# Order of work in a fused attention and FP4 feed-forward kernel: the DMA queue's steps, TensorE's loop, and the last tiles

## The chip, the cores and the metric

The kernel runs on one core of a Trainium2 chip. The metric is the time of one execution in microseconds of device time; lower is better. Before the change three runs took 539.43, 540.95 and 541.79 us, a median of 540.95 us.

## What is computed

The input x has 32 sequences of 128 tokens with 512 features, and each has a context of 128 tokens. Cut to what matters:

```python
# attention in each token: 16 heads of 32 features attend to one another ("bshd,bsgd->bshg")
Q = layernorm(x) @ Wq.T + bq ; K = ctx @ Wk.T + bk ; V = ctx @ Wv.T + bv
score  = einsum("bshd,bsgd->bshg", Q, K)       # 16 x 16 for each token
attn   = einsum("bshg,bsgd->bshd", softmax(score), V)
x = x + tanh(g_xattn) * (attn @ Wo.T + bo)
# feed forward with FP4 values (blocks of 16, FP8 scales) on both sides
y = layernorm(x)
bs = fp8(block_amax(y) / (6 * scale)) ; yq = round_e2m1(y / (bs * scale))
x = x + tanh(g_ffn) * ((yq * bs) @ (wq * ws).T * output_scale + bias)
```

## The kernel before, in words

One tile is one sequence: 128 tokens by 512 features. There are 32 tiles, 0 to 31 (LAST is 31). Every engine has its program written out by hand, with semaphores between them; nothing reorders it, so the order of the calls in each engine's block is the order of the work.

What one tile needs, in the names of the code (line numbers are those of the profile):

- SP (the DMA queue) loads the context, the transposed input and the residual rows: load_c (L172), load_x (L167), load_r (L177), 256 KB each. R is a ring of RING buffers.
- TensorE (PE) multiplies for K, Q and V (project, L1247 to L1249: each product is split into high and low parts, three matrix products for each of four slices, 12 in all). DVE and POOL turn K and Q and add biases. K is spread block-diagonally by four DMAs (spread_K, L213, KBD<-KA). V goes to DRAM (send_v, L186) and comes back in another layout (fetch_v, L192, VV<-v_scratch).
- PE forms the scores (L1310). DVE, ACT and POOL make the softmax; DVE turns it into PT, and spread_P (L203, PBD<-PT) spreads it with four DMAs. PE's attend (L1323) uses PBD and VV.
- ACT copies the result out (keep_o, L572, oS). SP writes it to DRAM (send_o, L219, o_scratch<-oS) and reads it back turned, once it has landed, with four DMAs (fetch_o, L226, oT<-o_scratch). ACT and POOL split it (high_o L579, low_o L406), and PE runs project_o. DVE adds it to the residual (attended, L900).
- The FP4 chain follows: layer norm (DVE, then ACT with eight small steps, newton2), normalise2 (ACT L601), block_max (DVE L915), block_scales (POOL, L392 to L402), over_scale, scaled, steps_of_y, add_steps, subtract_steps, clamp_low, clamp_high and dequantise (DVE and ACT in turn, in one bank of PSUM, b_Y), transpose_xdq (PE L1241), dequantised_T (ACT L629), feed_forward (PE L1356), output (DVE L936), store (SP L231).

In the steady part iteration i of PE's loop does project_o(i-2), attend(i-1), feed_forward(i-4), scores(i), project_Q(i+1), project_K(i+2), transpose_xdq(i-3), project_V(i+2). SP's iteration i follows attend(i-1), since its send_o(i-1), the last step of the iteration before, waits for keep_o. The queue's steps from one send_o to the next are

```python
send_v(i); load_r(i + 2); load_c(i + 3); store(i - 4)
fetch_o(i - 1)     # waits until send_o(i-1) has landed
fetch_v(i); spread_K(i + 1); spread_P(i); load_x(i + 4); send_o(i)
```

The last tiles are written out behind the loops. There PE fills gaps with small products whose results nobody reads (warm). For tile 31 the trip of the attention result through DRAM is replaced by transposes (last_heads_T L890, transpose_last_o).

Of the kernel before, what the change touches and what calls it, by code (L numbers as in the profile page):

```python
# [23 lines left out]
def build(nc, x, x_T, ctx_T, g_xattn, g_ffn, WqT, bq, WkT, bk, WvT, bv, WoT, bo, Wf, bf, x_scale, out):  # L24
# [9 lines left out]
    RING = 7  # L34
# [5 lines left out]
    with ExitStack() as stack:  # L40
# [46 lines left out]
        blk = sb("blk", [P, 8, NB])  # L87
        cq = sb("cq", [P, D])
# [61 lines left out]
        def per_token(ap):  # L150
            return ap.unsqueeze(1).to_broadcast([P, QD, H])

# [10 lines left out]
        def _(sp):  # L163
# [84 lines left out]

            load_half(0, 0, wraw[1], WkT)
            load_half(1, 0, wraw[0], WqT)  # L250
            load_c(0)
            load_x(0)
            load_half(0, 1, wraw[1], WkT)
            load_half(1, 1, wraw[0], WqT)
            load_r(0)
            load_half(2, 0, wraw[2], WvT)
            load_c(1)
            load_qk_bias()
            load_x(1)
            load_r(1)  # L260
            load_half(2, 1, wraw[2], WvT)
            load_f(0)
            load_f(1)
            load_c(2)
            load_rows(bvB, bv, bv_in)
            spread_K(0)
            load_o(0)
            load_r(2)
            load_c(3)
            send_v(0)  # L270
            load_x(2)
            load_o(1)
            spread_K(1)
            load_r(3)
            fetch_v(0)
            send_v(1)
            spread_P(0)
            load_rows(gbf, bf, gbf_in)
            load_x(3)
            load_rows(gbo, bo, gbo_in)  # L280
            send_o(0)
            load_c(4)
# [4 lines left out]
            spread_P(1)  # L287
            load_x(5)
            send_o(1)
# [12 lines left out]
            send_v(LAST - 3)  # L302
            load_r(LAST - 1)
            load_c(LAST)
            store(LAST - 7)
            fetch_o(LAST - 4)
            fetch_v(LAST - 3)
            spread_K(LAST - 2)
            spread_P(LAST - 3)
            send_o(LAST - 3)  # L310
            send_v(LAST - 2)
            load_r(LAST)
            store(LAST - 6)
            fetch_o(LAST - 3)
            fetch_v(LAST - 2)
            spread_K(LAST - 1)
            spread_P(LAST - 2)
            send_o(LAST - 2)
            send_v(LAST - 1)
            store(LAST - 5)  # L320
            fetch_o(LAST - 2)
            fetch_v(LAST - 1)
            spread_K(LAST)
            spread_P(LAST - 1)
            send_o(LAST - 1)
            send_v(LAST)
            fetch_o(LAST - 1)
            fetch_v(LAST)
            spread_P(LAST)
# [10 lines left out]
        def _(pool):  # L340
# [46 lines left out]
            def block_scales(t):  # L387
                def b(k):
                    return blk[:, k, :]
# [8 lines left out]
                if valid(t - 1):  # L398
                    pool.wait_ge(xdq_ok, t)
# [35 lines left out]

            zero_K()
            low_w(0, 0, wraw[1])
            low_ctx(0)
            zero_P()
            low_x(0)  # L440
            low_ctx(1)
            low_w(2, 0, wraw[2])
            bias_K(0)
            low_w(2, 1, wraw[2])
            low_x(1)
            bias_Q(0)
            low_ctx(2)
            bias_K(1)
            weight_scales()
            normalise_P(0)  # L450
            low_w(3, 0, wraw[0])
            low_x(2)
            bias_Q(1)
            bias_K(2)
            low_ctx(3)
            low_w(3, 1, wraw[0])
            normalise_P(1)
            low_x(3)
            low_o(0)
            bias_Q(2)  # L460
            residual(0)
            bias_K(3)
            low_ctx(4)
            low_x(4)
            for i in range(2, LAST - 2):
# [8 lines left out]
                residual2(i - 2)  # L474
            normalise_P(LAST - 2)
            block_scales(LAST - 4)
            low_o(LAST - 3)
            residual(LAST - 3)
            bias_Q(LAST - 1)
            bias_K(LAST)  # L480
            residual2(LAST - 4)
            normalise_P(LAST - 1)
            block_scales(LAST - 3)
            low_o(LAST - 2)
            residual(LAST - 2)
            bias_Q(LAST)
            residual2(LAST - 3)
            block_scales(LAST - 2)
            normalise_P(LAST)
            low_o(LAST - 1)  # L490
            residual2(LAST - 2)
            residual(LAST - 1)
            residual(LAST)
            block_scales(LAST - 1)
            residual2(LAST - 1)
# [4 lines left out]
        def _(act):  # L500
# [93 lines left out]
            def normalise2(t):  # L594
                w, s = ln2, t % 2
                act.wait_ge(ln2_r, 8 * t + 8)
                if valid(t - 1):
                    act.wait_ge(xdq_ok, t)
                else:
                    act.wait_ge(wlow_ok, 2)  # L600
                act.activation(b_Y[:, :], R[:, t % RING, :], ACT.Identity, bias=w[:, s, 11:12],  # L601
                               scale=w[:, s, 12:13]).then_inc(xh2_ok, 1)

            def steps_of_y(t):
                act.wait_ge(y_ok, t + 1)
                if valid(t - 1):
                    act.wait_ge(r_ok, t)
                act.activation(cq[:, :], b_Y[:, :], ACT.Abs, scale=A4).then_inc(cq_ok, 1)

            def clamp_low(t):  # L610
                act.wait_ge(r_ok, t + 1)
                act.activation(b_Y[:, :], b_Y[:, :], ACT.Relu, bias=F4_MAX).then_inc(low_ok, 1)  # L612

            def clamp_high(t):
                act.wait_ge(low_ok, t + 1)
                act.activation(b_Y[:, :], b_Y[:, :], ACT.Relu, bias=2 * F4_MAX, scale=-1.0).then_inc(cl_ok, 1)
# [876 lines left out]
```

## Time and profile before

| | before |
|---|---|
| median of 3 runs | 540.95 us (539.43 to 541.79) |
| the profiled execution, its own time | 537.56 us |
| its span in the profile | 535.8 us |
| PE busy | 499.4 us, 93% |
| DVE busy | 422.9 us, 79% |
| POOL busy | 387.6 us, 72% |
| ACT busy | 342.6 us, 64% |
| DMA: mean of 16 engines on the SP queue | 61.6% of the span |
| chain that ended last | PE 39%, SP's queue 31%, DMA 13%, ACT 5%, issue 5% |
| PE idle at 480 to 500 us | 6.0 of 20 us |

All times in the trace count from the start of the span. A row of a timeline gives the start, the length, the engine, the line and the operation; a merged row has the number of instructions behind an x. A row of the chain of waits gives start, length and what the end of the program depended on there. "SPq" is the issuing of a DMA by SP, "DMA a<-b" the transfer until it has landed.

### The profile page before, as it was taken

Reading aid. Unit: us, or ns where it says so; the run is one execution under the profiler, and the core shown is the slowest. Engines: PE = TensorE matmul, PEld = TensorE weight load, DVE = VectorE, ACT = ScalarE, POOL = GpSimd, SP = SyncE. Lnnn points to the kernel's source line nnn. Section 1 sums busy time; section 2 is a strip of 40 time slices with the busy share of each in tenths; the row PEclk is TensorE's granted clock in tenths of the full one; section 3 lists DMA queues with packets and bytes.
Section 4 is the critical chain, followed back from the end, with each engine's and each line's share of the span. In section 5 each row is a group of like instructions: output and inputs, shape, how many; then the busy total and the mean of one; then the engine's idle time right before and its main releaser. Section 6 shows DMA issues by size and latency. Waiting matters only on the chain.

```text
span 535.8 us, 11602 instructions
## 1 busy us (share of the span) xinstructions
PE 499.4 (93%) x3931; PEld 366.1 (68%) x3962; DVE 422.9 (79%) x755; ACT 342.6 (64%) x859; POOL 387.6 (72%) x431
## 2 busy tenths in 40 slices
PE   7899999999999999999999999999999999997785
PEld 2677777677777677667776777777777777774441
DVE  1799988778788888778888788888888888886663
ACT  3567876666677666566776666666677766655342
POOL 7887787887777777877777777887777778755530
PEclk9999999999999999999999999999999999998897
DMA  7776656666666666667676666667776766554311
GB/s 271 255 207 176 173 160 180 155 162 174 182 188 187 182 176 171 143 155 184 185 192 181 177 183 159 176 172 167 196 182 184 191 184 186 141 132 108 77 39 40
DMA packets 126347, 90.19 MB, mean 168 GB/s; under 512 B 76112, under 2 KB 91984, under 8 KB 126288
## 3 DMA queue, kind: packets, MB, share of 16 engines
q1 hardware_dynamic: 125760, 89.32, 61.6%
q8 instruction: 32, 0.52, 0.4%
q14 instruction: 27, 0.22, 0.1%
q10 hardware_dynamic: 528, 0.13, 0.1%
HBM read 47.73 MB, written 24.90 MB: 136 GB/s over the span
## 4 chain that ended last, share of the span: by engine, by line
PE 39%; SPq 31%; DMA 13%; ACT 5%; issue 5%; POOL 4%; DVE 3%; ACTq 0%; DVEq 0%; POOLq 0%
SPq L213 10%; PE bank L1247 9%; PE bank L1249 8%; PE bank L1248 8%; DMA PBD<-PT 8%; SPq L226 6%; PE bank L1323 6%; SPq L203 6%; PE bank L1356 3%; PE bank L1310 2%; ACT oS L572 2%; DMA o_scratch<-oS 2%; SPq L186 2%; DMA wraw<-in_L_xattn_Wq 2%; SPq L231 1%
## 5 line engine op out<-in xcount | busy, mean ns | idle before, releaser
L372 POOL TENSOR_TENSOR probs<-probs,srec 128x512 f32<-128x512 f32 x32 | 33.6, 1049 | 79.0 <-DVE srec L879 79.0
L612 ACT ACTIVATE bank<-bank 128x512 f32<-128x512 f32 x32 | 18.6, 582 | 81.0 <-DVE bank L957 81.0
L854 DVE STREAM_TRANSPOSE KA<-bank 128x512 f32<-128x512 f32 x32 | 34.5, 1078 | 36.2 <-DMA KBD<-KA 34.2
L1247 PE MATMUL bank<-WTh_o,oTh 128*128 128x512 f32 x128 | 51.9, 406 | 4.2 <-POOL oTl L406 3.6
L1247 PE MATMUL bank<-WTh_q,xTh 128*128 128x512 f32 x128 | 53.9, 421 | 0.2 <-DVE WTl_q L813 0.2
L1247 PE MATMUL bank<-WTh_v,cTh 128*128 128x512 f32 x128 | 52.9, 413 | 0.0
L1247 PE MATMUL bank<-WTh_k,cTh 128*128 128x512 f32 x128 | 51.0, 398 | 1.2 <-DVE KA L854 1.2
L1249 PE MATMUL bank<-WTh_o,oTl 128*128 128x512 f32 x128 | 50.9, 397 | 0.0
L1248 PE MATMUL bank<-WTl_o,oTh 128*128 128x512 f32 x128 | 50.8, 397 | 0.0
L1248 PE MATMUL bank<-WTl_k,cTh 128*128 128x512 f32 x128 | 50.6, 396 | 0.0
L1249 PE MATMUL bank<-WTh_q,xTl 128*128 128x512 f32 x128 | 50.6, 395 | 0.0
L1248 PE MATMUL bank<-WTl_q,xTh 128*128 128x512 f32 x128 | 50.6, 395 | 0.0
L1249 PE MATMUL bank<-WTh_k,cTl 128*128 128x512 f32 x128 | 50.6, 395 | 0.0
L1249 PE MATMUL bank<-WTh_v,cTl 128*128 128x512 f32 x128 | 50.6, 395 | 0.0
L1248 PE MATMUL bank<-WTl_v,cTh 128*128 128x512 f32 x128 | 50.5, 395 | 0.0
L406 POOL TENSOR_TENSOR oTl<-oT,oTh 128x512 fp32r<-128x512 f32 x31 | 40.7, 1311 | 11.3 <-ACT oTh L579 11.1
L385 POOL TENSOR_TENSOR R<-R,gbf 128x512 f32<-128x512 f32 x32 | 42.0, 1311 | 6.9 <-ACT bank L601 6.9
L363 POOL TENSOR_TENSOR QA<-QA,bqA 128x512 f32<-128x512 f32 x32 | 41.6, 1299 | 3.2 <-DVE QA L860 3.2
L353 POOL TENSOR_TENSOR cTl<-cin,cTh 128x512 fp32r<-128x512 f32 x32 | 41.5, 1298 | 2.5 <-ACT cTh L520 2.5
L359 POOL TENSOR_TENSOR KA<-KA,bkA 128x512 f32<-128x512 f32 x32 | 42.2, 1319 | 1.2 <-DVE KA L854 1.1
L1323 PE MATMUL bank<-PBD,VV 128*32 128x128 f32 x1024 | 34.9, 277 | 8.4 <-DMA PBD<-PT 8.1
L368 POOL TENSOR_TENSOR xTl<-xin,xTh 128x512 fp32r<-128x512 f32 x32 | 42.1, 1315 | 0.0
(140 smaller groups left out, 1365.1 us busy)
## 6 DMA issues: line engine op xcount, KB each, us to landing
cin<-in_ctx SPq DMA_DIRECT2D x32, 256.0 KB, 3.5
xin<-in_x_T SPq DMA_DIRECT2D x32, 256.0 KB, 3.0
R<-in_x SPq DMA_DIRECT2D x32, 256.0 KB, 3.1
KBD<-KA SPq DMA_DIRECT2D x128, 64.0 KB, 2.4
v_scratch<-vN SPq DMA_DIRECT2D x32, 256.0 KB, 2.5
VV<-v_scratch SPq DMA_DIRECT2D x32, 256.0 KB, 4.2
out<-R SPq DMA_DIRECT2D x32, 256.0 KB, 3.7
PBD<-PT SPq DMA_DIRECT2D x126, 64.0 KB, 2.0
```

Of the source, the lines that this page charges most:

```text
L213: sp.dma_start(KBD[q, j, :], KA[q, :]).then_inc(kbd_in, 16)
L353: pool.tensor_tensor(cTl[:, s, :], cin[:, s, :], cTh[:, s, :].bitcast(F32), ALU.subtract).then_inc(cT_lo, 1)
L359: pool.tensor_tensor(tokens(KA[:, :]), tokens(KA[:, :]), per_token(bkA[:, :]), ALU.add).then_inc(Kb_ok, 1)
L363: pool.tensor_tensor(tokens(QA[:, :]), tokens(QA[:, :]), per_token(bqA[:, :]), ALU.add).then_inc(Qb_ok, 1)
L368: pool.tensor_tensor(xTl[:, s, :], xin[:, s, :], xTh[:, s, :].bitcast(F32), ALU.subtract).then_inc(xT_lo, 1)
L385: pool.tensor_tensor(R[:, t % RING, :], R[:, t % RING, :], gbf[:, :], ALU.add).then_inc(x1b_ok, 1)
L406: pool.tensor_tensor(by_quadrant(oTl[:, :]), oT[:, :].rearrange("p (j k v) -> p j k v", j=NQ, k=KC), by_quadrant(oTh[:, :].bitcast(F32)), ...
L854: dve.transpose(by_token(KA[:, :]), heads(b_K[:, :])).then_inc(KA_ok, 1)
L1247: pe.matmul(bank[:, :], h_, WTh[i][:, k, :], start=(k == 0), stop=False)
L1248: pe.matmul(bank[:, :], h_, WTl[i][:, k, :], start=False, stop=False)
L1249: last = pe.matmul(bank[:, :], l_, WTh[i][:, k, :], start=False, stop=(k == KC - 1))
L1323: last = pe.matmul(b_PV[QD * j:QD * j + QD, P * pi:P * pi + P], VV[:, t % 2, HD * q:HD * q + HD], PBD[:, :, PAIR * b:PAIR * b + PAIR], sta ...
```

## The change

1. SP's steps have a new order. From one send_o to the next they are now send_o(i-1), fetch_o(i-1), spread_K(i+1), send_v(i+1), spread_P(i), fetch_v(i+1), store(i-4), load_r(i+3), load_c(i+4), load_x(i+4). The ring R grows from 7 to 8 buffers.
2. In PE's loop feed_forward(i-4) stands ahead of attend(i-1).
3. The FP4 chains of the last three tiles use two banks in turn (b_K is free by then), two halves of blk and cq, and weaker waits.
4. The loops end earlier, and the start and the last five tiles of every engine are written out in another order; the numbers of warm products differ.

```diff
-    RING = 7
+    RING = 8
-        blk = sb("blk", [P, 8, NB])
-        cq = sb("cq", [P, D])
+        blk = sb("blk", [P, 2, 8, NB])
+        cq = sb("cq", [P, 2, D])
+        def bank_Y(t):
+            return b_K if t in (LAST - 2, LAST) else b_Y
+        def apart(t):
+            return t >= LAST - 2
...
             for i in range(2, LAST - 3):
-                send_v(i)
-                load_r(i + 2)
-                load_c(i + 3)
+                send_o(i - 1)
+                fetch_o(i - 1)
+                spread_K(i + 1)
+                send_v(i + 1)
+                spread_P(i)
+                fetch_v(i + 1)
                 if i >= 4:
                     store(i - 4)
-                fetch_o(i - 1)
-                fetch_v(i)
-                spread_K(i + 1)
-                spread_P(i)
+                load_r(i + 3)
+                load_c(i + 4)
                 load_x(i + 4)
-                send_o(i)
...
-                if valid(t - 1):
-                    pool.wait_ge(xdq_ok, t)
+                if valid(t - 2):
+                    pool.wait_ge(xdq_ok, t - 1)
...
-                if valid(t - 1):
+                if t == 0:
+                    act.wait_ge(wlow_ok, 2)
+                elif apart(t):
+                    act.wait_ge(xdq_ok, t - 1)
+                    act.wait_ge(KA_ok, NT)
+                else:
                     act.wait_ge(xdq_ok, t)
...
-            for i in range(4, LAST - 1):
+            for i in range(4, LAST - 3):
                 project_o(i - 2)
+                feed_forward(i - 4)
                 attend(i - 1)
-                feed_forward(i - 4)
                 scores(i)
...
+            project_o(LAST - 5)
+            scores(LAST - 3)
+            attend(LAST - 4)
+            project_Q(LAST - 2)
+            project_K(LAST - 1)
+            feed_forward(LAST - 7)
+            project_V(LAST - 1)
+            project_Q(LAST - 1)
+            scores(LAST - 2)
+            attend(LAST - 3)
+            project_o(LAST - 4)
+            project_K(LAST)
+            transpose_xdq(LAST - 6)
+            project_V(LAST)
             attend(LAST - 2)
...
```

SP, one turn of its loop before. KBD<-KA is spread_K, PBD<-PT spread_P, VV fetch_v, and R, cin and xin are the loads:

```order
L219 DMA o_scratch<-oS 128x512
L186 DMA v_scratch<-vN 128x512
L177 DMA R<-in_x 128x512
L172 DMA cin<-in_ctx 128x512
L231 DMA out<-R 128x512
L226 DMA oT<-o_scratch 32x4x128 x4
L192 DMA VV<-v_scratch 128x16x32
L213 DMA KBD<-KA 32x512 x4
L203 DMA PBD<-PT 32x512 x4
L167 DMA xin<-in_x_T 128x512
```

And one turn of the same loop after the change:

```order
L225 DMA o_scratch<-oS 128x512
L232 DMA oT<-o_scratch 32x4x128 x4
L219 DMA KBD<-KA 32x512 x4
L192 DMA v_scratch<-vN 128x512
L209 DMA PBD<-PT 32x512 x4
L198 DMA VV<-v_scratch 128x16x32
L237 DMA out<-R 128x512
L183 DMA R<-in_x 128x512
L178 DMA cin<-in_ctx 128x512
L173 DMA xin<-in_x_T 128x512
```

The same ten steps stand in both. fetch_o has moved right behind send_o, and fetch_v, the store and the three loads stand between spread_P and the next send_o.

PE in its loop before: the end of project_o, attend, feed_forward, scores and the start of project_Q.

```order
L1249 MATMUL bank<-WTh_o,oTl 128x512
L1323 MATMUL bank<-PBD,VV 32x128 x16
L1356 MATMUL bank<-WfT,xdT 128x512 x4
L1310 MATMUL bank<-KBD,QA 32x128 x16
L1247 MATMUL bank<-WTh_q,xTh 128x512
```

The same place after:

```order
L1325 MATMUL bank<-WTh_o,oTl 128x512
L1432 MATMUL bank<-WfT,xdT 128x512 x4
L1399 MATMUL bank<-PBD,VV 32x128 x16
L1386 MATMUL bank<-KBD,QA 32x128 x16
L1323 MATMUL bank<-WTh_q,xTh 128x512
```

feed_forward has moved between project_o and attend.

DVE at the end, before: over_scale(31), scaled(31), the two steps of tile 31, output(30) and dequantise(31).

```order
L944 RECIPROCAL blk<-blk 128x32
L948 TENSOR_TENSOR bank<-bank,blk 128x512
L952 SCALAR_TENSOR_TENSOR bank<-cq,bank 128x512
L957 SCALAR_TENSOR_TENSOR bank<-cq,bank 128x512
L936 SCALAR_TENSOR_TENSOR R<-bank,oscale,R 128x512
L964 SCALAR_TENSOR_TENSOR xdq<-bank,blk 128x512
```

After, from add_steps(30) to dequantise(31):

```order
L984 SCALAR_TENSOR_TENSOR bank<-cq,bank 128x512
L976 RECIPROCAL blk<-blk 128x32
L989 SCALAR_TENSOR_TENSOR bank<-cq,bank 128x512
L980 TENSOR_TENSOR bank<-bank,blk 128x512
L968 SCALAR_TENSOR_TENSOR R<-bank,oscale,R 128x512
L996 SCALAR_TENSOR_TENSOR xdq<-bank,blk 128x512
L984 SCALAR_TENSOR_TENSOR bank<-cq,bank 128x512
L989 SCALAR_TENSOR_TENSOR bank<-cq,bank 128x512
L968 SCALAR_TENSOR_TENSOR R<-bank,oscale,R 128x512
L996 SCALAR_TENSOR_TENSOR xdq<-bank,blk 128x512
```

The steps of tile 30, output(29) and dequantise(30) now stand inside tile 31's chain; before they were ahead of it.

## Rows read from the trace of the kernel before

**Rows 1.** The page, part 1: busy us, share of the span and instructions.

```profile
PE 499.4 (93%) x3931; PEld 366.1 (68%) x3962; DVE 422.9 (79%) x755; ACT 342.6 (64%) x859; POOL 387.6 (72%) x431
```

**Rows 2.** Chain of waits, whole span: attend(3), attend(18), attend(19), attend(26).

```profile
86.85 1.12 PE bank L1323 x32
...
314.13 1.01 PE bank L1323 x32
...
328.75 1.01 PE bank L1323 x32
...
431.21 1.06 PE bank L1323 x32
```

**Rows 3.** Chain of waits at 238 to 254 us.

```profile
238.98 1.12 PE bank L1323 x32
...
240.13 0.61 ACT oS L572
...
240.75 0.33 SPq L219
...
243.15 0.38 SPq L226
...
250.82 3.18 DMA PBD<-PT
```

**Rows 4.** The page, part 6: DMA, count, KB each, median us from issue to landing.

```profile
R<-in_x SPq DMA_DIRECT2D x32, 256.0 KB, 3.1
...
v_scratch<-vN SPq DMA_DIRECT2D x32, 256.0 KB, 2.5
...
out<-R SPq DMA_DIRECT2D x32, 256.0 KB, 3.7
PBD<-PT SPq DMA_DIRECT2D x126, 64.0 KB, 2.0
o_scratch<-oS SPq DMA_DIRECT2D x31, 256.0 KB, 2.0
```

**Rows 5.** Timeline of SP's queue at 315 to 318 us.

```profile
315.83 0.33 SPq L219 DMA_DIRECT2D o_scratch<-oS  x1
...
317.68 0.45 SPq L231 DMA_DIRECT2D out<-R  x1
```

**Rows 6.** SP's queue at 47 to 52 us, and fetch_v's landings at 40 to 90 us.

```profile
47.62 1.75 SPq L226 DMA_DIRECT2D oT<-o_scratch  x4
49.47 2.41 SPq L213 DMA_DIRECT2D KBD<-KA  x4
...
DMA to landing us min/median/max: 3.8/3.9/3.9
```

**Rows 7.** Timeline at 248 to 251 us: low_o(14) and the start of project_o(14).

```profile
248.36 1.30 POOL L406 TENSOR_TENSOR oTl<-oT,oTh 128x512 fp32r<-128x512 f32 x1
...
250.76 0.39 PE L1247 MATMUL bank<-WTh_o,oTh 128*128 128x512 f32 x1
```

**Rows 8.** PE's waits at 0 to 90 us: total, times, longest.

```profile
PE bank L1323 <- DMA PBD<-PT: 2.6, 4, 1.3
...
PE bank L1247 <- DVE KA L854: 1.2, 1, 1.2
PE bank L1275 <- DVE wdiag L984: 0.6, 1, 0.6
```

**Rows 9.** Timelines at the end: feed_forward(27), scores(31), attend(31), last_heads_T, attended(31).

```profile
485.69 1.49 PE L1356 MATMUL bank<-WfT,xdT 128*128 128x512 bf16 x3 [3.86 <-ACT xdT L629]
...
491.44 1.06 PE L1310 MATMUL bank<-KBD,QA 128*32 128x128 f32 x32
...
504.89 1.41 PE L1323 MATMUL bank<-PBD,VV 128*32 128x128 f32 x32
...
508.62 0.70 DVE L890 STREAM_TRANSPOSE oS<-bank 128x512 f32<-128x512 f32 x1
...
514.62 0.75 DVE L900 SCALAR_TENSOR_TENSOR R<-bank,tg,R 128x512 f32<-128x512 f32 x1 [0.89 <-PE bank L1249]
```

More of the change, by code:

```diff
@@ new lines, in _ @@
+            ln1_var(LAST - 1)
+            dequantise(LAST - 6)
+            output(LAST - 7)
+            block_max(LAST - 5)
+            scores_max(LAST - 2)
+            less_max(LAST - 2)
+            Q_T(LAST - 1)
+            exp_sum(LAST - 2)
+            over_sum(LAST - 2)
+            over_scale(LAST - 5)
+            scaled(LAST - 5)
+            ln1_mean(LAST)
+            P_T(LAST - 2)
+            attended(LAST - 4)
+            ln2_stats(LAST - 4)
+            ln2_mean(LAST - 4)
@@ L1173, in _ @@
+            ln2_var(LAST - 4)
+            add_steps(LAST - 5)
+            subtract_steps(LAST - 5)
+            K_T(LAST)
             ln1_var(LAST)
-            ln2_stats(LAST - 3)
-            ln2_mean(LAST - 3)
-            ln2_var(LAST - 3)
-            output(LAST - 5)
+            dequantise(LAST - 5)
             scores_max(LAST - 1)
+            V_out(LAST)
+            block_max(LAST - 4)
             less_max(LAST - 1)
-            dequantise(LAST - 4)
+            output(LAST - 6)
@@ L1181, in _ @@
             exp_sum(LAST - 1)
             over_sum(LAST - 1)
+            over_scale(LAST - 4)
+            P_T(LAST - 1)
+            scaled(LAST - 4)
+            attended(LAST - 3)
+            add_steps(LAST - 4)
+            ln2_stats(LAST - 3)
+            subtract_steps(LAST - 4)
+            Q_T(LAST)
+            ln2_mean(LAST - 3)
+            attended(LAST - 2)
+            ln2_var(LAST - 3)
+            dequantise(LAST - 4)
+            ln2_stats(LAST - 2)
+            scores_max(LAST)
@@ L1192, in _ @@
-            ln2_stats(LAST - 2)
-            ln2_mean(LAST - 2)
-            ln2_var(LAST - 2)
-            scores_max(LAST)
-            less_max(LAST)
-            dequantise(LAST - 3)
-            output(LAST - 4)
-            block_max(LAST - 2)
-            exp_sum(LAST)
-            over_sum(LAST)
+            attended(LAST - 1)
             over_scale(LAST - 2)
+            last_heads_T()
             scaled(LAST - 2)
-            P_T(LAST)
-            add_steps(LAST - 2)
-            subtract_steps(LAST - 2)
@@ L1207, in _ @@
-            dequantise(LAST - 2)
-            attended(LAST - 1)
             ln2_stats(LAST - 1)
+            last_low_o()
             ln2_mean(LAST - 1)
             ln2_var(LAST - 1)
-            output(LAST - 3)
-            last_heads_T()
+            add_steps(LAST - 2)
+            dequantise(LAST - 3)
+            subtract_steps(LAST - 2)
+            attended(LAST)
             block_max(LAST - 1)
-            last_low_o()
-            over_scale(LAST - 1)
-            scaled(LAST - 1)
@@ L1218, in _ @@
-            attended(LAST)
-            add_steps(LAST - 1)
-            subtract_steps(LAST - 1)
             ln2_stats(LAST)
@@ L1223, in _ @@
             ln2_var(LAST)
+            dequantise(LAST - 2)
+            over_scale(LAST - 1)
+            scaled(LAST - 1)
+            output(LAST - 3)
+            block_max(LAST)
+            last_scales()
+            add_steps(LAST - 1)
+            over_scale(LAST)
+            subtract_steps(LAST - 1)
+            scaled(LAST)
             output(LAST - 2)
             dequantise(LAST - 1)
-            block_max(LAST)
-            last_scales()
-            over_scale(LAST)
-            scaled(LAST)
             add_steps(LAST)
```

452 lines of the change are left out of this document (250 added, 202 removed).

## The prediction, made before the result was known

> **What bounds the kernel now.** I read the busy shares first [rows 1]: PE is busy 93% of the span, so a change can take away PE's waits and little else. Then I followed attend from tile to tile in the chain of waits [rows 2]. From attend(18) to attend(19) it is 14.62 us (328.75 - 314.13), and the chain between them is PE alone: that is PE's own work for a tile, the floor of the period. From attend(3) to attend(26) it is 344.36 us, 14.97 a tile. So 23 x 0.35 = 8 us of the steady part are waits.
>
> Which wait it is stands in the chain at 238 us [rows 3]. It does not run over PE's products but over one loop of SP's queue: attend starts at 238.98, keep_o at 240.13, send_o is issued at 240.75, fetch_o at 243.15, the last spread_P at 250.82, and that lands 3.18 us later, at 254.0, where the next attend can start. The loop takes 15.0 us, 0.4 over the floor. Here attend waits for PBD, and the ten steps of the queue are what is long.
>
> Three places can win: this loop, the start, and the last tiles, where PE has gaps.
>
> **The start.** Until 90 us PE waited 1.2 us for K's transpose (project_K(1) stood right behind project_K(0)), 0.6 for wdiag, and 1.3 at the worst attend [rows 8]. The new order puts project_Q(0) and project_V(0) between the first two K products, and scores(1) ahead of attend(0), so these three, 3.1 us, are covered. Against that, the second half of Wk is now loaded seventh instead of fifth; two more 512 KB transfers ahead of it make it late. I put 0.8 us on that, since Q's half comes earlier and the queue of DVE work is the same. Sum: -2.3 us (between -3.1 and +1).
>
> **The loop of SP.** The PBD path gets shorter: of the steps between send_o and spread_P the store, two loads and fetch_v are gone. But fetch_o now stands directly behind send_o and waits for its landing. Before, four steps were issued in that time (243.15 - 240.75 = 2.40 us [rows 3]) and the landing took 2.0 [rows 4], so it was hidden. Call L the time from send_o to the start of fetch_o. There are now three loops that can set the period:
>
> - PE's own work, 14.62.
> - attend, keep_o and the issue of send_o, 1.77 from attend's start [rows 3], then L, then fetch_o's four issues and landing, high_o (0.65, a copy like keep_o's) and low_o, then project_o and feed_forward. Before, low_o(14) ended at 249.66, and project_o(14) began at 250.76, 1.1 later [rows 7]. Turning PE's order takes about 0.9 of this slack, since feed_forward now stands in the path from project_o to attend. Without transfers in between, fetch_o to low_o's end is 1.5 + 2.0 + 0.65 + 1.35 = 5.5, project_o and feed_forward 3.7: the loop is L + 11.05. At 2.05 it is harmless; it reaches 14.62 at L = 3.6.
> - The queue itself, and this I take to be the one that decides. Behind spread_P there now come fetch_v, store and three loads, and the next send_o is sixth in this line. From fetch_o's start to fetch_v's issue SP needs 1.85 for fetch_o, 2.45 for spread_K [rows 6], 0.45 for send_v (the spacing of single issues in rows 5) and 2.5 for spread_P (four issues like spread_K's), 7.25 in all. fetch_v lands 3.85 later with four spreads ahead of it [rows 6]. How fast the rest follows is in the burst of before: send_o at 315.83 lands after 2.0, the store, fourth behind it, is issued 1.85 later and lands after 3.7 [rows 4, 5]. That is 3.55 us for four transfers of 256 KB, 0.89 each, though they were issued 0.46 apart: they land one after another. I take 0.84, because the landings at single tiles were a little denser. Store, three loads and send_o make 4.2 us. So from one landing of send_o to the next it takes D = 7.25 + 3.85 + 4.2 = 15.3 us.
>
> D does not count as long as send_o comes late enough to find the line empty. At a period of 14.62 it doesn't: L grows by 0.68 a tile until the second loop holds PE back, which is at L = 15.3 - 11.05 = 4.25. From then on the period is 15.3. Over 23 tiles this is 23 x (15.3 - 14.97) = +7.6 us, less the growth of L once, 2.2: +5.4 us. Turning PE's order gains nothing here, since attend then waits behind project_o and not for PBD. The bounds: at best the floor, 23 x (14.62 - 14.97) = -8; at worst a D of 16, if transfers are as slow as the last spread of rows 3, 3.18 instead of 2.0 [rows 4].
>
> The Trainium skill, "DMA: Bandwidth & Descriptors", section on queues, rings and completion order, states that a semaphore increment of a DMA lands only after every earlier write from the same DMA engine. The landings in rows 4 and 5 agree: each comes after those issued before it. The same page's section on the anatomy of one DMA fits 2.0 us plus bytes / 436 GB/s; by an estimate from it five transfers of 256 KB follow each other in 3.0 us instead of 4.2, D would be 14.1, and PE's floor would set the period, which is the first rival below. Rows 4 and 5 show 0.89 us for each instead of 0.6.
>
> **The last tiles.** project_o(26) began about at 443 (attend(26) at 431.21 [rows 2], a period more, less its own 2.8 us), and scores(31) ended at 492.5 [rows 9]: 49.5 us, with the same eleven projections in both kernels. PE's work in it is about 43.7 us (eleven projections of 2.8, the rest in attend, scores and feed_forward); feed_forward(27) waited 3.86 for xdT [rows 9], and what came behind it ran slower (it took 1.49 itself). In the new order the attention steps run ahead of the feed forward, with only one wait left, for PBD(30), of some 1.5 us. I get 44.5: -5.0 us. From scores(31) to attended(31) it was 22.1 us (514.62 - 492.5). There attend(31) ended at 506.3 and last_heads_T began 2.3 us later, because output(28) was ahead of it on DVE and waited for its feed forward; the softmax stood behind POOL's block_scales(29), about 1 us, and attend(31) took 1.41 instead of 1.1, as PE had idled ahead of it. The new order takes output out of the way and leaves one block_scales ahead: I count 17.3, of which 1.5 for a faster PE ahead of attend(31): -4.8. From attended(31) to the end it was 21.2. With two banks tile 31 need not wait for tile 30, but DVE now does add_steps, subtract_steps and dequantise of tile 30 and output(29) inside tile 31's chain: +1.3. Five warm products instead of nine ahead of the last transposes: -1.6. For handovers between engines that I did not count, some 25 at 0.04: +1.1. Sum: -9.0 us (between -12 and -3).
>
> **Sum.** -2.3 + 5.4 - 9.0 = -5.9 us. The profiled execution of 537.56 becomes 531.7 (span 535.8 to 529.9). The median of the runs was 3.4 above the profiled one; on it I forecast 535.0 us.
>
> **Rivals.**
>
> - *The queue's loop doesn't bind.* If transfers that are queued together follow each other at 0.7 us or less, D is under 14.62 and the steady part runs at PE's floor, say 14.65: 23 x -0.32 = -7.4. With the other terms -18.7, so 522 us. For it: attend(18) to attend(19) show that SP's work fits into 14.62. Against it: rows 4 and 5.
> - *The same loop, but slow, and the change loses.* In rows 3 the last spread took 3.18 instead of 2.0: there are stretches in which transfers are slow. Before, only the part between send_o and spread_P met them; now every transfer is in the loop. At D = 15.9: 23 x 0.93 = 21.4, less 2.8 for L's growth, -11.3 for both ends: +7.3, 548 us. It decides where 23 (D - 14.97), less L's growth of D - 13.1, reaches 11.3: from D = 15.6 on.
> - *The end doesn't pay.* If the attention of tiles 29 and 30 waits for project_o and the PBD spreads as before, the end gives 3 instead of 9.0: 541 us, no difference that can be measured. Against it: the gap ahead of feed_forward(27) goes in any case.
>
> **How the numbers follow.** What a measurement of this kernel can tell from no change is about 0.5%, 2.7 us: under 538.2 is faster, over 543.7 slower. Forecast 0.45, first rival 0.25, second 0.18, third 0.12. Faster: 0.37 of the forecast, 0.25, 0 and 0.02, together 0.64. Same: 0.06, 0, 0.02, 0.08, together 0.16. Slower: 0.02, 0, 0.16, 0.02, together 0.20. The range reaches from just below the first rival to just below the second: 520 to 547. The forecast's own range is 529 to 541.
>
> **What would show it.** Right: attend to attend is 15.1 to 15.5 us in the steady part, PE waits ahead of project_o for low_o and no longer ahead of attend for PBD, and SP's fetch_o waits over 1 us for o_scratch at each tile, with o_scratch landing after 3.5 to 4.5 us. The first rival: periods of 14.6 and o_scratch still at 2 to 3. The second: periods near 16, DMA engines less busy than 62%. The end is right if scores(31) to attended(31) takes under 19 us, and last_heads_T starts with the end of attend(31). The forecast fails if loads that stand ahead of send_o in the queue don't hold up its landing; then everything is up to the start and the end.

## The result, and the profile after the change

The change made the kernel slower. After: 556.38 us (median of 4 runs, 555.38 to 559.17). Before, on the same chip: 541.37 us (4 runs, 539.43 to 542.21). The ratio is 1.0291, with a 95% interval of 1.0244 to 1.0338. I had forecast 535.0 us, and the time lies outside my range. Ratios here and below are taken over runs in the faster of two states alone (one run each of e2 and e5 fell in the slower), and are not exactly the quotients of the medians given with them.

The page after, busy us and shares of the span (compare [rows 1]), then the chain that ended last:

```profile
span 554.5 us, 11602 instructions
PE 500.2 (90%) x3931; PEld 366.7 (66%) x3961; DVE 419.1 (76%) x755; ACT 337.0 (61%) x859; POOL 387.3 (70%) x431
...
DMA 32%; PE 22%; SPq 20%; POOL 8%; ACT 7%; DVE 5%; issue 5%; ACTq 0%; DVEq 0%; POOLq 0%
```

PE does the same work (500.2 us against 499.4) in a longer span. In the chain DMA has gone from 13% to 32% and PE from 39% to 22%: the program now ends over transfers.

The chain of waits after, whole span; all rows but the landing are attend, for tiles 0, 3, 26, 30 and 31 (compare [rows 2, 9]):

```profile
47.06 1.05 PE bank L1399 x32
...
93.63 1.05 PE bank L1399 x32
...
458.53 1.05 PE bank L1399 x32
...
513.02 1.13 PE bank L1399 x32
...
522.78 4.56 DMA PBD<-PT
...
527.38 1.12 PE bank L1399 x32
```

With attend(3) and attend(26) as marks, the 18.7 us between the spans (554.5 and 535.8) fall into three parts:

| part | before | after | difference | forecast |
|---|---|---|---|---|
| start, to attend(3) | 86.85 | 93.63 | +6.8 | -2.3 |
| steady, attend(3) to attend(26) | 344.4 (14.97 a tile) | 364.9 (15.87 a tile) | +20.5 | +5.4 |
| end, attend(26) to the end | 104.6 | 96.0 | -8.6 | -9.0 |

The steady part is most of the loss. PE in the same 355 us of the steady part, before and then after, is a view by window: length, PE busy and its instructions, granted clock, DMA share, GB/s.

```profile
95.00:450.00 355.00, 344.77 (x2841) 1.00 0.67 176
```

```profile
95.00:450.00 355.00, 328.00 (x2664) 1.00 0.59 167
```

PE idled 10.2 us of it before and 27.0 after. What it waited for after, at 90 to 450 us (total, times, longest):

```profile
PE bank L1323 <- POOL oTl L412: 20.9, 17, 2.2
PE bank L1399 <- DMA PBD<-PT: 4.4, 7, 1.6
```

So project_o waits for low_o. Before, that wait was 0.6 us in all, and attend's wait for PBD was 5.5. Behind low_o stands SP. Its longest wait over the whole span:

```profile
SPq L232 <- DMA o_scratch<-oS: 100.6, 29, 5.4
```

fetch_o waits 3.5 us a tile for the landing of send_o. And the slack of the queue is gone. Before the change SP came to send_o early and waited there for ACT's copy in each of 24 turns; after, in 12 of 23, and briefly. Before, then after, at 90 to 450 us:

```profile
SPq L219 <- ACT oS L572: 64.2, 24, 3.3
```

```profile
SPq L225 <- ACT oS L587: 5.6, 12, 1.1
```

One turn in the timeline of SP's queue, one of the longer ones:

```profile
305.03 1.75 SPq L232 DMA_DIRECT2D oT<-o_scratch  x4
306.88 2.41 SPq L219 DMA_DIRECT2D KBD<-KA  x4
309.40 0.51 SPq L192 DMA_DIRECT2D v_scratch<-vN  x1
310.02 3.47 SPq L209 DMA_DIRECT2D PBD<-PT  x4
313.59 0.52 SPq L198 DMA_DIRECT2D VV<-v_scratch  x1
314.16 1.37 SPq L237 DMA_DIRECT2D out<-R  x1
315.57 0.43 SPq L183 DMA_DIRECT2D R<-in_x  x1
...
317.09 0.38 SPq L225 DMA_DIRECT2D o_scratch<-oS  x1
321.48 1.75 SPq L232 DMA_DIRECT2D oT<-o_scratch  x4
```

From fetch_o's start to the next fetch_o's start it is 16.45 us; the 23 turns from 99 to 465 us took 15.90 on average (14.58 to 16.79), and I had forecast 15.3. Two issues in this turn are longer than I had priced them: spread_P with 3.47 instead of 2.5, the store with 1.37 instead of 0.45. Then send_o is issued at 317.09 and SP stands still until 321.48. The landing of send_o at 90 to 450 us (before, it was 2.0 at the median and 2.8 at most):

```profile
DMA to landing us min/median/max: 2.9/4.1/5.8
```

And one turn of the loop over PE, in the chain of waits from attend(24) to attend(25):

```profile
426.43 1.05 PE bank L1399 x32
...
428.13 4.89 DMA o_scratch<-oS
...
434.36 2.02 DMA oT<-o_scratch
...
436.40 0.64 ACT oTh L594
...
437.12 1.28 POOL oTl L412
...
441.58 0.81 PE bank L1432 x3
442.39 0.66 PE bank L1399 x17
```

That is the second loop of the prediction, L + 11.05, here 15.96 us with an L of 4.89. In eight of the 23 turns from attend(3) to attend(26) the time is L + 10.9 to L + 11.1, and there its length is set by L alone. The others took 11.2 to 14.2 more than L.

### The profile page after: what moved, and what is told of

Same layout as the page of the kernel before. It is cut to its first block, busy times and chain, and to the rows that moved or that the text cites. A ratio compares the mean times of both kernels' runs of the same rounds, so it can differ in the third digit from the quotient of the medians.

```text
span 554.5 us, 11602 instructions
## 1 busy us (share of the span) xinstructions
PE 500.2 (90%) x3931; PEld 366.7 (66%) x3961; DVE 419.1 (76%) x755; ACT 337.0 (61%) x859; POOL 387.3 (70%) x431
## 4 chain that ended last, share of the span: by engine, by line
DMA 32%; PE 22%; SPq 20%; POOL 8%; ACT 7%; DVE 5%; issue 5%; ACTq 0%; DVEq 0%; POOLq 0%
DMA o_scratch<-oS 19%; SPq L232 6%; DMA oT<-o_scratch 6%; PE bank L1323 5%; SPq L209 5%; PE bank L1325 4%; PE bank L1324 4%; SPq L219 4%; PE bank L1399 4%; POOL oTl L412 4%; DMA PBD<-PT 4%; PE bank L1432 2%; ACT oS L587 2%; ACT oTh L594 2%; DMA wraw<-in_L_xattn_Wq 2%
## 5 line engine op out<-in xcount | busy, mean ns | idle before, releaser
L1323 PE MATMUL bank<-WTh_o,oTh 128*128 128x512 f32 x128 | 53.4, 417 | 26.1 <-POOL oTl L412 25.6
L1323 PEld LDWEIGHTS bank<-WTh_o,oTh 128*128 128x128 f32 x128 | 24.6, 192 | 41.1 <-issue 35.2
L587 ACT ACTIVATE oS<-bank 128x512 f32<-128x512 f32 x31 | 18.5, 597 | 51.8 <-PE bank L1399 51.8
L594 ACT ACTIVATE oTh<-oT 128x512 fp32r<-128x512 f32 x31 | 19.6, 631 | 42.4 <-DMA oT<-o_scratch 40.1
```

The costliest lines, as they stand in the source:

```text
L587: act.activation(oS[:, :].rearrange("p (m k v) -> p m k v", m=NQ, k=KC), b_PV[:, :].rearrange("p (v k m) -> p m k v", k=KC, m=NQ), ACT.Cop ...
L594: act.activation(by_quadrant(oTh[:, :]), oT[:, :].rearrange("p (j k v) -> p j k v", j=NQ, k=KC), ACT.Copy).then_inc(oT_hi, 1)
L1323: pe.matmul(bank[:, :], h_, WTh[i][:, k, :], start=(k == 0), stop=False)
```

## The experiments

The theory after the result: the new order of SP's queue costs all of the steady part, since send_o's landing queues behind five transfers and fetch_o holds the whole queue until then. Rival A: PE's turned order costs it. Rival B: it is the issues of SP, not the transfers. Ratios below are to the kernel before, on the same chip in the same series (medians 538.37, 539.85 and 537.41 us), with their 95% intervals. "Period" is (attend(26) - attend(3)) / 23.

### One part at a time

**e1: the kernel after, with the SP loop of before.**

```diff
             for i in range(2, LAST - 3):
-                send_o(i - 1)
+                send_v(i)
+                load_r(i + 2)
+                load_c(i + 3)
+                if i >= 4:
+                    store(i - 4)
                 fetch_o(i - 1)
+                fetch_v(i)
                 spread_K(i + 1)
-                send_v(i + 1)
                 spread_P(i)
-                fetch_v(i + 1)
-                if i >= 4:
-                    store(i - 4)
-                load_r(i + 3)
-                load_c(i + 4)
                 load_x(i + 4)
+                send_o(i)
```

> The changed kernel with one thing undone: in the loop SP's ten steps stand as before (send_o, send_v, load_r, load_c, store, fetch_o, fetch_v, spread_K, spread_P, load_x); start and end as changed, PE's order still turned. Theory 1 (send_o queues behind the fetch and four transfers, and fetch_o waits for it): the period falls from 15.87 back to about 14.9, 23 tiles x 0.9 = 21 us, so 556 - 21 = 535 us; o_scratch lands after 2.0 us again. Rival (PE's turned order takes the slack of low_o, whatever SP does): the period stays above 15.5 and the time above 548 us.

Measured: 536.44 us, ratio 0.9964 (0.9937 to 0.9991). The period is 15.13, and send_o lands after 2.0 us again at the median. The loss of 2.9% is gone.

**e2: the kernel before, with the SP loop of after** and RING = 8.

```diff
-                send_v(i)
-                load_r(i + 2)
-                load_c(i + 3)
+                send_o(i - 1)
+                fetch_o(i - 1)
+                spread_K(i + 1)
+                send_v(i + 1)
+                spread_P(i)
+                fetch_v(i + 1)
                 if i >= 4:
                     store(i - 4)
...
+                load_r(i + 3)
+                load_c(i + 4)
                 load_x(i + 4)
-                send_o(i)
```

> The kernel before with one thing done: SP's loop in the new order (and the ring of 8 that it needs); PE's order, start and end as before. Theory 1: the period rises from 14.97 to about 15.9, +20 us over 23 tiles, 541 + 20 = 561 us. Rival (PE's turned order is what costs): under 545 us. A third reading, that half of the period's growth is SP's order and half is feed_forward ahead of attend: about 550 us.

Measured: 557.34 us, 1.0293 (1.0218 to 1.0367). The period is 15.67, send_o lands after 4.5 us at the median. The one edit, without any other, costs as much as the whole change: rival A is out as the main cause. In this kernel attend has PE's old place, and the late queue reaches it by both ways: at 90 to 450 us PE waited 13.2 us for PBD and 6.3 for low_o.

**e3: the kernel before, with PE's order turned.**

```diff
             for i in range(4, LAST - 1):
                 project_o(i - 2)
-                attend(i - 1)
                 feed_forward(i - 4)
+                attend(i - 1)
```

> The kernel before with PE's order alone turned in the loop: feed_forward(i-4) ahead of attend(i-1). Theory 1: the loop over SP's queue (attend, keep_o, send_o, ..., spread_P, attend) doesn't contain feed_forward, so the time stays within 2 us of 541. Rival: low_o's slack of 1.1 us is used up and project_o waits, up to 0.5 us a tile, 552 us. The other rival: attend no longer waits for PBD, since 0.9 us of work stands ahead of it, and the time falls to about 535.

Measured: 543.87 us, 1.0104 (1.0059 to 1.0149), a loss of 5.5 us where I had expected 2 at most. PE's waits in it at 90 to 450 us:

```profile
PE bank L1247 <- POOL oTl L406: 5.6, 9, 1.2
PE bank L1323 <- DMA PBD<-PT: 4.0, 7, 0.9
```

In the old queue fetch_o is the fifth step behind send_o, so low_o has little slack, and feed_forward in the path from project_o to attend uses it up. The wait for low_o rises from 0.6 to 5.6 us, that for PBD falls by only 1.5.

**e4: the kernel before, with the new last tiles** (two banks, the weaker waits, RING = 8, the order of tiles 27 to 31 on all engines; start and loops as before).

```diff
+        def bank_Y(t):
+            return b_K if t in (LAST - 2, LAST) else b_Y
...
-                if valid(t - 1):
-                    pool.wait_ge(xdq_ok, t)
+                if valid(t - 2):
+                    pool.wait_ge(xdq_ok, t - 1)
```

> Start and loops as before, only the last tiles in the new order with two banks. By the trace of the changed kernel the stretch from attend(26) to the end took 96.0 instead of 104.6 us: 541 - 8.6 + 0.9 (attend stands behind feed_forward in the one and not in the other) = 533 us. If the end gained only because the tiles reached it later and with more slack (a slow loop leaves finished work behind it): 538 us or more.

Measured: 532.13 us, 0.9889 (0.9849 to 0.9929), a gain of 6 us. From attend(26) (428.8) to the end of the span (528.1) it is 99.3 us, against 104.6 before: -5.3, of which 3.0 lie between scores(31) and attended(31). The two banks and the new order were not separated: with the old waits the new order would deadlock, since block_max(31) stands ahead of dequantise(30).

**e7: the kernel before, with the new start** (all engines up to tile 3). Its edit on SP, the first steps:

```diff
-            load_half(0, 0, wraw[1], WkT)
...
+            load_r(0)
+            load_half(0, 0, wraw[1], WkT)
...
-            load_x(0)
-            load_half(0, 1, wraw[1], WkT)
...
+            load_half(0, 1, wraw[1], WkT)
...
+            load_x(0)
+            load_half(2, 1, wraw[2], WvT)
```

> The kernel before with the changed start alone, on all engines; loops and end as before. By the traces attend(3) begins 3.9 us later in the changed kernel with SP's old loop than in the kernel before. Theory: the new start by itself costs 3 to 4 us, 541 to 543 us beside 538 to 539 of before. Rival (the start is neutral or better, as forecast, and it was SP's order in the first turns that cost): under 538 us.

Measured: 543.26 us, 1.0076 (1.0053 to 1.0099), 3.4 us slower. attend(0) starts at 47.0 (43.4 before), attend(3) at 89.5. The new start is a loss by itself. Of the 6.8 us in the table 2.7 are there at attend(3) in e7, and 3.6 at attend(0); in e1, which has it too, attend(3) came at 90.8. The rest of the 6.8 is SP's new loop in its first turns: with it and the old start (e2) attend(3) came at 89.0, 2.2 later than before.

### Transfers or issues, and whether another queue helps

**e5: the kernel after, with small loads.** From tile 8 on the loads of context, x_T and x fetch 16 of 512 columns; that data is left out of the computation. Issues, order and waits stay.

```diff
-                sp.dma_start(R[:, t % RING, :], x[t]).then_inc(r_in[t % RING], 16)
+                w = D if t < RING else BLK
+                sp.dma_start(R[:, t % RING, 0:w], x[t][:, 0:w]).then_inc(r_in[t % RING], 16)
```

> The changed kernel, with the loads of the context, the transposed input and the residual rows cut to 16 of 512 columns from tile 8 on (the rest of each tile is what stood in the buffer, so part of the work is left out); every DMA, wait and instruction stays, only 750 KB of each tile's queued data is gone. Theory 1 (send_o lands late because it stands behind the bytes of the loads): o_scratch lands after 2.0 to 2.5 us instead of 3 to 5, the period falls to 15.0 or less and the time to about 536 us. Rival 2 (the cost is that fetch_o is issued at all right behind send_o, and SP stalls while issuing, 12 us of issues a period, whatever the bytes): it stays at 550 or more.

Measured: 526.13 us, 0.9711 (0.9631 to 0.9792), 10 us less than expected. The period over all is 14.51, and 14.4 from tile 9 on. The landing of send_o:

```profile
DMA to landing us min/median/max: 2.0/2.0/4.3
```

PE waited 2.0 us for low_o where it was 20.9. So it is the bytes ahead of send_o, 768 KB a turn, that delay the landing, and rival B is out as the main cause.

**e8: the kernel after, with the store and the three loads issued by ACT's queue** in the loop, behind ACT's own work of the tile.

```diff
-                if i >= 4:
-                    store(i - 4)
-                load_r(i + 3)
-                load_c(i + 4)
-                load_x(i + 4)
+                if i < 4:
+                    load_r(i + 3)
+                    load_c(i + 4)
+                    load_x(i + 4)
...
+            def loads(i):
+                act.wait_ge(out_ok, i - 3)
+                act.dma_start(out[i - 4], R[:, (i - 4) % RING, :]).then_inc(stored[(i - 4) % RING], 16)
...
+                loads(i)
```

> The changed kernel, with the store and the three loads of each loop turn issued by ACT on its own queue, behind steps_of_y. The same bytes, another queue. Theory 1 in its strict form (order within one queue): send_o lands after 2.0 to 2.5 us and the period is 14.7 to 15.0, 532 to 538 us. Rival (the DMA engines' bandwidth, whatever the queue): landings of 3 us and more wherever the loads are in flight, 545 us or more. ACT pays up to 1.8 us of issues a tile in a stretch in which it waits for DVE.

Measured: 556.27 us, 1.0296 (1.0229 to 1.0362), no better than after. send_o now lands after 2.2 us at the median. But the chain of waits shows who pays:

```profile
302.24 4.88 DMA PBD<-PT
...
307.17 1.12 PE bank L1412 x32
...
308.94 2.00 DMA o_scratch<-oS
...
317.75 5.41 DMA PBD<-PT
```

The last spread of P, 2.0 us at the median in [rows 4], takes 4.9 and 5.4 in these two turns (all spreads of P at 90 to 450 us: 3.2 at the median, 6.0 at most), and PE's waits at 90 to 450 us have moved:

```profile
PE bank L1412 <- DMA PBD<-PT: 27.0, 16, 3.4
```

Another queue didn't make the megabyte a turn disappear: ACT issued it at 301.8 to 303.7 us in the first of these turns, beside the spreads of P (300.4 to 302.8), and 5 us ahead of send_o. What matters is which transfer of the chain has the bulk ahead of it or beside it. The edit moved the loads in time as well as to another queue; other places for them in ACT's program were not tried.

### Other orders of the same ten steps

All five have the start of before and the new last tiles, and fill SP's wait for send_o with issues. The times of e9, e11 and e12 came out 3 to 5 us below what I had expected, that of e10 12 us below, and that of e6 6 us above.

**e6**: store and loads ahead of fetch_o, PE's old order. Against the queue's loop of after:

```diff
                 send_o(i - 1)
+                if i >= 4:
+                    store(i - 4)
+                load_r(i + 3)
+                load_c(i + 4)
+                load_x(i + 4)
                 fetch_o(i - 1)
...
                 fetch_v(i + 1)
-                if i >= 4:
-                    store(i - 4)
-                load_r(i + 3)
-                load_c(i + 4)
-                load_x(i + 4)
```

> Start and PE's loop as before, the new end, and SP's loop in a third order: send_o, store, load_r, load_c, load_x, fetch_o, spread_K, send_v, spread_P, fetch_v. The landing of send_o is covered by four issues again, and fetch_v with its many small packets no longer stands ahead of spread_K and spread_P. Theory 1: spread_P is issued about 1 us earlier than before, the period comes to PE's 14.65, 4 to 7 us less than the kernel with the new end alone (532), so 526 us. Rival (fetch_v at the end of the line holds up the next send_o as the loads did): 535 us or more.

e6 measured: 531.82 us, 0.9869 (0.9786 to 0.9951), period 15.00. Within this wide interval that is what e4 has (0.9889): no gain from the new order of the loop can be told. send_o lands after 2.0, but behind it the store waits for output of tile i-4, and everything behind it waits too (14.1 of the 45.0 us at once; at 90 to 450 us it is 18.0 in 24 turns):

```profile
SPq L237 <- DVE R L968: 45.0, 30, 14.1
```

**e9**: e6 with the store moved to the end of the turn. **e10**: e9 with PE's order turned, as in e3.

```diff
                 send_o(i - 1)
-                if i >= 4:
-                    store(i - 4)
                 load_r(i + 3)
...
                 fetch_v(i + 1)
+                if i >= 4:
+                    store(i - 4)
```

> As the kernel with the loads between send_o and fetch_o (531.8 beside 539.9 of before), but the store stands last, behind fetch_v: send_o, load_r, load_c, load_x, fetch_o, spread_K, send_v, spread_P, fetch_v, store. In the profile of that kernel the store waited 0.7 us at each turn for output, behind send_o, and with it fetch_o. Theory 1 (what stands between send_o and spread_P counts): 0.7 us less a turn where SP's loop binds, 2 to 5 us less in all, 527 to 530 us beside 539. Rival (that kernel's slow turns come from fetch_o's landing behind the loads, 3.98 us in its chain of waits, and not from the store): no gain, 531 to 533.

e9 measured: 522.47 us, 0.9749 (0.9706 to 0.9793), period 14.68. With the store at the end, where its data is ready, the gain goes from 1.3% to 2.5%. The steady part is at PE's floor for the old order, 14.62.

> The same with PE's order turned, feed_forward ahead of attend. In the run with small loads the turned order had a period of 14.4 us where the old order has 14.6, as PE's gap of 0.16 us ahead of feed_forward is gone. Theory: where nothing of the queue binds, 0.2 us a tile is gained, up to 4 us, 524 to 528; where low_o's path binds (it got 5 us slower when the order was turned in the kernel before) it loses: 535 or more. I expect the loss to win, since fetch_o here still lands behind three loads: about 534.

e10 measured: 522.17 us, 0.9733 (0.9684 to 0.9783), period 14.64. Turning PE's order brings nothing here that can be told, and not the loss that I had expected: PE waits for low_o 3.8 us, 7 times, with three loads ahead of fetch_o.

**e11**: e9 with load_x moved behind the store. **e12**: e11 with PE's order turned.

```diff
                 load_c(i + 4)
-                load_x(i + 4)
                 fetch_o(i - 1)
...
                     store(i - 4)
+                load_x(i + 4)
```

> PE's order as before; SP: send_o, load_r, load_c, fetch_o, spread_K, send_v, spread_P, fetch_v, store, load_x. Two loads cover send_o's landing of 2.0 us (0.33 + 2 x 0.46 and a wait of 0.7), two transfers follow spread_P. Theory 1 by its own numbers: send_o comes behind fetch_v, store and load_x, which is 7.25 + 3.85 + 3 x 0.84 = 13.6 us from one landing to the next, under PE's 14.6, so it doesn't hold anything up: send_o lands after 2.0 to 2.4 us, and the time is that of the store-last kernel or 1 to 2 us better, 526 to 530. Rival (any load ahead of send_o holds it up): landings over 2.5 us, 534 or more.

e11 measured: 523.06 us, 0.9751 (0.9706 to 0.9796), period 14.64: like e9.

> The same with PE's order turned. fetch_o now has only two loads ahead of it, so low_o ends earlier than in the kernel before, and the turned order may pay: 14.4 to 14.6 a tile and 522 to 528 us. If low_o's path still binds in the slow stretch from 90 to 300 us, 531 or more.

e12 measured: **518.39 us, 0.9660 (0.9626 to 0.9694)**, period 14.44, the fastest of all, 19 us below the kernel before. Only two loads stand between send_o and fetch_o, and low_o is in time for the turned order. Its PE in the steady part, and the one wait left at 90 to 450 us:

```profile
95.00:450.00 355.00, 354.49 (x2970) 1.00 0.66 182
```

```profile
PE bank L1323 <- POOL oTl L412: 0.4, 2, 0.2
```

The start of one turn of SP's queue in it:

```profile
307.42 0.32 SPq L225 DMA_DIRECT2D o_scratch<-oS  x1
308.10 0.33 SPq L183 DMA_DIRECT2D R<-in_x  x1
308.47 0.46 SPq L178 DMA_DIRECT2D cin<-in_ctx  x1
309.45 1.75 SPq L232 DMA_DIRECT2D oT<-o_scratch  x4
```

fetch_o starts 2.03 us after send_o, and two issues, 0.8 us, fill a part of that wait. The DMA share (0.66) is that of before (0.67): as many transfers, in an order in which PE hardly waits for any of them.

## Why the prediction was wrong

**What held.** The mechanism did: fetch_o waits for the landing of send_o, the landing queues behind fetch_v, store and loads, L grows (4.1 us to the landing at the median), and PE waits ahead of project_o for low_o. Of the signs that I named these stand in the profile after; the period of 15.1 to 15.5 doesn't, and the wait for PBD, which was to go, fell only from 5.5 to 4.4 us. In the turn shown above, the loop over PE came out as L + 11.07 against the L + 11.05 forecast (its terms, 1.77 + 5.5 + 3.7, add up to 10.97, and nothing there says what the rest is; the instructions of rows 7 are those of tile 13, not 14, which changes no number). The rule that I took from the Trainium skill ("DMA: Bandwidth & Descriptors", section "Queues, rings and completion order"), that the semaphore increment of a DMA lands only after every earlier write from the same DMA engine, fits e2 and e5: with the loads ahead of send_o it lands after 4.5 us, with them cut down after 2.0. The fit on the same page (section "Anatomy of one DMA", where it is made for DMAs issued by GpSimd, and these are SP's) gave 0.6 us for a transfer in a row and, by an estimate from it, a D of 14.1 (the first rival). The measured turns, 15.90 on average, speak against it.

**The step that failed first: the size of D, in the term for SP's issues.** I summed 7.25 + 3.85 + 4.2 = 15.3. Over the 23 turns from 99 to 465 us it is 15.90: from fetch_o's start to fetch_v's issue 7.85 instead of 7.25, and from there to the next fetch_o, behind the landing of send_o, 8.05, which is what I had. So on average the part with the transfers, the uncertain one, was right (it is 6.84 to 9.30 in single turns, so a match to the hundredth is luck), and the part I took as given, SP's issues, was 0.6 us short. In the turn shown it was 1.3 short (8.56), with 7.89 for the transfers. Of the 0.6, 0.25 is there in every turn: without any slow issue it takes 7.5, since each step costs a little more with the gaps between issues, send_v most (0.62 instead of 0.45). The rest are single slow issues. spread_P's four took 2.42 at the median, as priced, but 3.0 to 3.7 in five of the 23 turns. In the timeline by line, one of the 91 issues of spread_P took up to 1.8 us where the median is 0.58 (ns, min/median/max, first and last start):

```profile
L209 SPq DMA_DIRECT2D PBD<-PT x91: 507/584/1835, 89.7 to 439.9; - x91
```

The kernel before has such issues too (there spread_P's four took 3.0 to 3.9 us in 7 of 24 turns), so it is not the new order that makes them:

```profile
L203 SPq DMA_DIRECT2D PBD<-PT x96: 507/590/2021, 98.3 to 443.9; - x96
```

There, though, SP had slack at send_o (64.2 us of waits) that could take them up, and after the change it had hardly any (5.6 us). The store's 1.2 us at the median (0.45 in my price) lies in the part that came out at 8.05, and is no part of the miss.

Over the steady part the period was 15.87 instead of 15.3: 23 x 0.57 = 13.1 us more than forecast, and the 2.2 us that I had credited for the growth of L didn't come either, as L was 3.5 and 3.7 us in the two turns ahead of attend(3) already. Together that is 15.1 of the 24.6 us by which the profiled execution (556.34) missed my 531.7; 9.1 are the start, and 0.4 the end. The result is the second rival, "the same loop, but slow" (D = 15.9, 548 us), and its signs stand: periods near 16, and DMA engines 57.0% busy. Its reason doesn't, as the part with the transfers was not slow, and its 548 left out the loss at the start. I had put its point of decision at D = 15.6, only 0.3 above my estimate, and still gave it 0.18. With a sum that prices every issue at its quiet value, the error in this term could only go up.

**The start** was forecast as -2.3 and is +2.7 to +3.6 by itself (e7), and +6.8 with the queue's first turns. The three waits that I named did go, but K's chain became later by more. The timeline after, at the start:

```profile
17.32 5.65 DVE L845 TENSOR_TENSOR WTl_q<-wraw,WTh_q 128x1024 fp32r<-128x1024 f32 x2
...
17.50 0.47 PE L1323 MATMUL bank<-WTh_k,cTh 128*128 128x512 f32 x1 [2.03 <-DVE WTl_k L845]
...
23.02 0.50 PE L1323 MATMUL bank<-WTh_q,xTh 128*128 128x512 f32 x1 [2.48 <-DVE WTl_q L845]
...
23.90 0.63 PE L1323 MATMUL bank<-WTh_q,xTh 128*128 128x512 f32 x1
```

project_K(0) begins at 17.50 (15.12 before), as the low part of Wk comes later, and project_Q(0) waits 2.48 more for Wq's, whose two products took 5.65 us on DVE (3.44 before). And the wait cost more than itself: after PE's 2.48 us of idleness the granted clock was 0.50 (1.2 GHz) from 23.9 to 27.0 us, where it was 1.00 before the change, single products took 0.63 us instead of 0.40, and project_Q(0) took 4.45 us instead of 2.91. I had written that "the queue of DVE work is the same". It was not: its order had changed, and I costed the loads and not the engine that turns them into weights.

**The end** was forecast as -9.0 and is -8.6, from three parts. From project_o(26) to the end of scores(31) I had 44.5, down from 49.5: it is 470.51 to 514.98, 44.5. From there to attended(31) I had 17.3 and put the mark at 19; it is 19.5, down from 22.1:

```profile
513.92 1.05 PE L1386 MATMUL bank<-KBD,QA 128*32 128x128 f32 x32
...
534.49 0.75 DVE L932 SCALAR_TENSOR_TENSOR R<-bank,tg,R 128x512 f32<-128x512 f32 x1 [0.97 <-PE bank L1325]
```

So this step failed. The largest single cause stands in the chain shown first: the last spread of P landed after 4.56 us, against the 2.0 I had used. last_heads_T did start with attend(31)'s end (528.53 against 528.50), as forecast. From attended(31) to the end I had 0.8 more than the 21.2 of before; it is 20.0, 1.2 less. The two misses cancel. Alone (e4) the last tiles gave 5.3: with the old queue in the loop ahead of them, attend(26) to scores(31) became only 1.2 us shorter. In e6, with another queue order but PE's old order, it was 5.4 shorter (56.0 against 61.4), so what the last tiles gain depends on the queue's order in the loop ahead of them.

**"Turning PE's order gains nothing here"** held for the queue that it was written about: with SP's new loop the period is 15.67 in the old PE order (e2) and 15.87 in the turned one. It doesn't carry over to other queues. Turning costs 5.5 us with SP's old loop, where low_o has little slack (e3), and gains 4.7 where it has enough (e12 against e11).

**What the sum is made of.** Alone, the edits are +2.9% (queue), +1.0% (PE), +0.8% (start) and -1.1% (end), 3.6% together, and the whole is 2.9%. They don't add exactly. A reason that fits, and was not tested by itself, is that queue and PE's order load the same path through low_o, and that the last tiles gained more behind the new queue (8.6 against 5.3).

**What stays open.** Why single issues of SP now and then take over 1 us was not found. Nor was the share of the two banks in the end's gain. Before the change, the turns between 100 and 300 us mostly took 15.0 to 15.8 us and later ones 14.6; in e9, e11 and e12 this is gone, and I can't say why.

## What to carry to other kernels

In a queue that issues in order, a step that waits for a landing makes a loop of everything queued ahead of the write: add up that loop, with issue times averaged over many turns, the slow ones among them, and take a sum of quiet ones as a lower end. Between a write and its read-back put a few issues whose data is ready, and move the rest of the bulk behind the last transfer that anyone waits for. e12 does that with the same ten steps. It is 3.4% faster than the kernel before, of which the new last tiles alone give 1.1% (e4) and PE's turned order about 0.9% (e12 against e11). Moving the bulk to another queue did not help where it then ran beside transfers of the chain (e8), and an order on an engine can cost in one queue order and pay in another, so the two have to be tried together.

## What the runs showed of the hardware that I had not expected

- The first issue behind fetch_v is slow, whatever it is. The store there takes 1.17 us at the median in the kernel after and 1.19 in e12, and 1.14 in e5, where the loads are small; a single such issue took 0.45 in rows 5. Before the change spread_K stood there, and its four issues took 3.49 at the median, against 2.41 after. So it goes with fetch_v, and not with a full queue.
- PE's own time for a tile depends on the order: 14.62 us with attend ahead of feed_forward, 14.38 with feed_forward ahead (e12, attend at 204.69 and 219.07). The profile before shows PE idle for 0.16 us ahead of feed_forward at each of 24 tiles, but that is not the reason. There the first of feed_forward's four products has no record in the trace (L1356 x3). In e11 all four have one, the period is the same 14.62, and the chain shows no gap:

```profile
206.33 1.01 PE bank L1399 x32
207.35 0.97 PE bank L1432 x4
```

  So the wait named in e10's expectation is none, and where the 0.24 us lies was not found. In e12:

```profile
204.69 1.01 PE bank L1399 x32
...
219.07 1.01 PE bank L1399 x32
```

- At the start DVE's two products for Wq's low part took 5.65 us (3.44 before) with POOL at work beside them all the time; POOL's first product for Wv took 3.48 (2.43 before, when DVE was idle for most of it). That the two slow each other fits this, but was not measured by itself.
